# First edge layer of a graph network: gathering 96 wide normalised rows instead of 192 wide projected ones

**Trace summary.** How to read it: one execution, slowest core, us unless ns; L and a number is a source line. 1 busy time by engine, 2 the same in 40 slices (tenths; PEclk the granted TensorE clock), 3 DMA queues, 4 the chain that set the end, 5 groups by cost and what they waited for, 6 DMA issues and landing times. The chain is left out here.

```text
span 2364.9 us, 43959 instructions
## 1 busy us (share of the span) xinstructions
PE 1545.5 (65%) x8119; PEld 1147.3 (49%) x8119; DVE 1708.9 (72%) x6985; ACT 592.3 (25%) x1718; POOL 1701.0 (72%) x1794
## 2 busy tenths in 40 slices
PE   5566666666666666665776676666666666666675
PEld 4333433343343443343446666655566655566542
DVE  8777777777777777777657776777777777777767
ACT  5222222222222222222462212212221222212213
POOL 6777777777777777776457777777777777777733
PEclk8778888888888888887778888898888899988986
DMA  5333333333333333333034444444444444444421
GB/s 177 91 91 90 92 91 91 92 89 92 91 90 92 92 89 92 91 90 78 28 100 120 118 119 117 119 118 119 118 117 119 118 119 117 117 120 118 116 73 60
DMA packets 214454, 240.60 MB, mean 102 GB/s; under 512 B 97210, under 2 KB 165562, under 8 KB 214426
## 3 DMA queue, kind: packets, MB, share of 16 engines
q0 software_dynamic: 79872, 164.11, 28.0%
q1 hardware_dynamic: 134182, 76.07, 11.8%
q10 hardware_dynamic: 372, 0.12, 0.0%
HBM read 226.85 MB, written 13.26 MB: 102 GB/s over the span
## 5 line engine op out<-in xcount | busy, mean ns | idle before, releaser
L495 POOL DMA_INDIRECT rows<-table,indices x832 | 801.6, 964 | 258.6 <-issue 255.8
L543 POOL DMA_INDIRECT rows<-table,indices x832 | 793.2, 953 | 267.4 <-issue 243.3
L762 PE MATMUL ps<-onehot,msg 128*97 128x128 f32 x1664 | 290.4, 329 | 392.4 <-DVE sum_feat L1018 389.4
L762 PEld LDWEIGHTS ps<-onehot,msg 128*97 128x97 f32 x1664 | 234.4, 197 | 551.4 <-DVE sum_feat L1018 529.8
L668 ACT ACTIVATE ends<-ps,is_end 128x96 f32<-128x96 f32 x832 | 215.6, 342 | 829.8 <-PE ps L846 826.4
L752 PE MATMUL ps<-w_edge,stream 128*128 128x384 f32 x832 | 412.7, 633 | 0.0
L1106 DVE TENSOR_TENSOR_SCAN scanned<-stream,ps 96x512 f32<-96x512 f32 x208 | 252.8, 1215 | 198.3 <-PE ps L838 195.7
L990 DVE TENSOR_TENSOR pre<-rows,ps 128x768 f32<-128x768 f32 x208 | 198.5, 954 | 234.1 <-DMA rows<-table,indices 231.5
L838 PE MATMUL ps<-ident,rows 128*96 128x128 f32 x832 | 147.6, 305 | 278.5 <-DMA rows<-table,indices 277.7
L1085 DVE TENSOR_SCALAR onehot<-columns,dst_rel 128x128 f32<-128x128 f32 x832 | 248.8, 299 | 97.5 <-PE ps L854 91.9
L1009 DVE TENSOR_SCALAR onehot<-columns,dst_rel,gate 128x128 f32<-128x128 f32 x832 | 285.9, 344 | 31.7 <-DVE gate L999 16.3
(11 more groups left out here) (112 smaller groups left out, 1211.1 us busy)
## 6 DMA issues: line engine op xcount, KB each, us to landing
stream<-same_dst SPq DMA_DIRECT2D x208, 192.0 KB
rows<-table,indices POOLq DMA_INDIRECT x1664
stream<-in_edge_attr_t SPq DMA_DIRECT2D x208, 64.0 KB, 2.1
indices<-in_src_lanes SPq DMA_DIRECT2D x416, 2.0 KB, 1.7
table<-rows SPq DMA_DIRECT2D x13, 386.0 KB, 3.4
table<-pre SPq DMA_DIRECT2D x13, 384.0 KB, 2.5
stream<-inv_degree SPq DMA_DIRECT2D x13, 192.0 KB, 2.8
out<-x_nodes SPq DMA_DIRECT2D x13, 192.0 KB, 1.9
```

The lines of the kernel that those rows point to most:

```text
L495: nc.gpsimd.indirect_dma_start(rows[:, slot, j * ROW0:(j + 1) * ROW0], None, table0[:, :], bass.IndirectOffsetOnAxis(ap=indices[:, slot, j ...
L543: nc.gpsimd.indirect_dma_start(rows[:, slot, j * ROW1:(j + 1) * ROW1], None, table1[:, :], bass.IndirectOffsetOnAxis(ap=indices[:, slot, j ...
L762: last = nc.tensor.matmul(ps[0:D + 1, 4 + slot % 2, j * P:(j + 1) * P], msg[:, slot % 2, j, :], onehot[:, slot % 2, j, :], start=True, sto ...
```

**Starting point.**

- time, median of 3: 2356.19 us (2355.14 to 2358.79)
- span of the profiled execution: 2364.9 us
- GpSimd busy: 1701.0 us, 72%
- VectorE busy: 1708.9 us, 72%
- TensorE matmul busy: 1545.5 us, 65%
- ScalarE busy: 592.3 us, 25%
- 600 to 1110 us (first edge stage): TensorE, VectorE, GpSimd busy of 510 us: 321.61, 372.84, 387.17 us
- same stretch: granted TensorE clock, share of DMA: 0.83 of full speed, 0.36

**Reference program.**

```python
h = jnp.maximum(_layernorm(x, axis=-1), 0.0)
# layer 0
edge_input = jnp.concatenate([h[src], edge_attr], axis=-1)          # 96 + 32 wide
messages = _gelu(edge_input @ mW1 + mb1) @ mW2 + mb2
gates = jax.nn.sigmoid(_gelu(edge_input @ gW1 + gb1) @ gW2 + gb2)
aggregated = jax.ops.segment_sum(messages * gates, dst, num_segments=x.shape[0])
update = _gelu(jnp.concatenate([h, aggregated], axis=-1) @ uW1 + ub1) @ uW2 + ub2
x = x + _norm(h + update) * ln_g + ln_b
# layer 1: normalise again, sum and maximum of gathered rows per destination, two batch norms
```

**Modification.** The table holds the normalised 96 wide rows `h` themselves. The prologue computes statistics in batches, normalises into `h_nodes` and stores it. For each group of edges, TensorE now turns the gathered rows (4 transposes), ScalarE copies them above the 32 attribute rows in `stream`, and TensorE multiplies the 128 deep operand with the stacked weights, one product of 192 columns for each tile. The biases come in with VectorE's addition. The transposes for `h_feat` and the shift of `x` by `ln_b` move into the first edge steps, of which 16 instead of 8 are written out; the clearing of `max_feat` moves from VectorE ahead of the node update to GpSimd at the start. The bias `ub1` goes into the GELU of the update.

```diff
-        table0 = nc.dram_tensor("table0", (NPAD, ROW0), F32)
+        table0 = nc.dram_tensor("table0", (NPAD, D), F32)
...
-        w_table0 = sb("w_table0", [D + 1, ROW0])
-
-
-        w_edge = sb("w_edge", [P, GROUP, ROW0])
+
+        w_edge = sb("w_edge", [P, ROW0])
+        b_edge = sb("b_edge", [P, 2, ROW0])
...
+        BATCHES = ((0, 1), (1, 3), (3, 5), (5, 7), (7, 9), (9, 11), (11, 12), (12, NCH))
+
+        HF0 = 2
+
+        def turned_beside(at):
+
+            return at - HF0 if isinstance(at, int) and 0 <= at - HF0 < NCH else None
...
+            for c in range(NCH):
+                sp.wait_ge(prep_h, c + 1)
+                sp.dma_start(tile_rows(table0)[:, c * 4:c * 4 + 4, :], h_chunk_rows(c)).then_inc(prep_stored, 16)
...
-                sp.dma_start(stream[:, slot, 0:P], edge_attr_t[:, bass.ds(at * P, P)])\
+                sp.dma_start(stream[D:P, slot, :], edge_attr_t[:, bass.ds(at * CHUNK, CHUNK)])\
                   .then_inc(attr_loaded[slot], 16)
+                if isinstance(at, int) and at == RING - 1:
+                    sp.wait_ge(same_made, 1)
+                    sp.dma_start(same_dst.rearrange("(p t) -> p t", p=P), same).then_inc(same_stored, 16)
...
+            nc.gpsimd.memset(max_feat[:, :], 0.0).then_inc(maxima_zero, 1)
+
+            for b, (first, end) in enumerate(BATCHES):
+                tiles = slice(first * 4, end * 4)
+                pool.wait_ge(prep_stats, b + 1)
+                nc.gpsimd.tensor_scalar(node_eps[:, tiles], node_mv[:, tiles, 1], LN_EPS, None, ALU.add)\
+                  .then_inc(prep_eps, 1)
+                pool.wait_ge(prep_eps, b + 1)
+                nc.gpsimd.tensor_tensor(node_rstd[:, tiles], node_eps[:, tiles], power[:, tiles], ALU.pow)\
+                  .then_inc(prep_rstd, 1)
+
+            pool.wait_ge(prep_stored, 16 * NCH)
...
             def gather0(step):
                 at, slot, turn = step.item()
                 wait(pool, index_loaded[slot], (turn + 1) * 16)
-                wait(pool, pre_added, at - RING + 1)
+                wait(pool, rows_turned, at - RING + 1)
                 hold(pool, pool_passed)
                 for j in range(GROUP):
                     nc.gpsimd.indirect_dma_start(
-                        rows[:, slot, j * ROW0:(j + 1) * ROW0], None, table0[:, :],
+                        rows[:, slot, j * D:(j + 1) * D], None, table0[:, :],
                         bass.IndirectOffsetOnAxis(ap=indices[:, slot, j:j + 1], axis=0)).then_inc(gathered[slot], 16)
             walk_edges(pool, 0, gather0)
...
+            for b, (first, end) in enumerate(BATCHES):
+                act.wait_ge(prep_nmr, b + 1)
+                for c in range(first, end):
+                    for t in range(c * 4, c * 4 + 4):
+                        last = nc.scalar.activation(h_nodes[:, t, :], x_nodes[:, t, :], ACT.Relu,
+                                                    bias=node_nmr[:, t:t + 1], scale=node_rstd[:, t:t + 1])
                     last.then_inc(prep_h, 1)
-                if (c := step.item(3)):
-                    at, slot, turn = c
-                    wait(act, prep_product, at + 1)
-                    wait(act, prep_stored[slot], turn * 16)
-                    nc.scalar.activation(pre[:, slot, :].rearrange("p (b f) -> p b f", b=2),
-                                         ps[:, 2 + 2 * slot:4 + 2 * slot, 0:2 * ROW0], ACT.Copy).then_inc(prep_evac, 1)
-            walk_nodes(act, 3, prepare)
...
             def edges0(step):
+                if (c := step.item(0)):
+                    at, slot, turn = c
+                    wait(act, rows_turned, at + 1)
+                    wait(act, pre_product, at - RING + 1)
+                    nc.scalar.activation(stream[0:D, slot, :], ps[0:D, 6 + slot % 2, :], ACT.Copy).then_inc(rows_kept, 1)
                 if (c := step.item(1)):
                     at, slot, turn = c
                     wait(act, logits_done, at + 1)
...
                     nc.scalar.activation(gate_act[:, slot % 2, :, :], z[:, :, 1, :], ACT.Gelu).then_inc(gate_gelu, 1)
                     wait(act, summed, at - 1)
                     nc.scalar.activation(msg[:, slot % 2, :, 0:D], z[:, :, 0, :], ACT.Gelu).then_inc(msg_gelu, 1)
+                    if (n := turned_beside(at)) is not None:
+                        act.wait_ge(prep_turned, n + 1)
+                        nc.scalar.activation(h_feat[:, n * CHUNK:(n + 1) * CHUNK], ps[0:D, 6 + (slot + 1) % 2, :],
+                                             ACT.Copy).then_inc(prep_kept, 1)
             act.wait_ge(u1_ready, 1)
-            walk_edges(act, 1, edges0)
+            walk(act, NG, 1, RING, EARLY, edges0)
...
-                    for j in range(4):
-                        last = nc.tensor.matmul(ps[:, 2 + 2 * slot + j // 2, (j % 2) * ROW0:(j % 2 + 1) * ROW0],
-                                                h_chunk[:, slot, j * P:(j + 1) * P], w_table0[:, :],
-                                                start=True, stop=True)
-                    last.then_inc(prep_product, 1)
-            walk_nodes(pe, 2, prepare)
...
             def edges0(step):
                 if (c := step.item(0)):
                     at, slot, turn = c
-                    wait(pe, attr_loaded[slot], (turn + 1) * 16)
-                    wait(pe, pre_added, at - 1)
-                    for j in range(GROUP // 2):
-                        last = nc.tensor.matmul(
-                            ps[:, 2 * (slot % 2) + j, 0:2 * ROW0], stream[:, slot, 0:P],
-                            w_edge[:, 2 * j:2 * j + 2, :].rearrange("p t f -> p (t f)"), start=True, stop=True)
-                    last.then_inc(pre_product, 1)
+                    wait(pe, gathered[slot], (turn + 1) * 64)
+                    wait(pe, rows_kept, at - 1)
+                    if isinstance(at, int) and turned_beside(at - 1) is not None:
+                        pe.wait_ge(prep_kept, turned_beside(at - 1) + 1)
+                    for j in range(GROUP):
+                        last = nc.tensor.transpose(ps[0:D, 6 + slot % 2, j * P:(j + 1) * P],
+                                                   rows[:, slot, j * D:(j + 1) * D], ident[:, :])
+                    last.then_inc(rows_turned, 1)
                 if (c := step.item(2)):
                     at, slot, turn = c
                     wait(pe, msg_gelu, at + 1)
...
                         last = nc.tensor.matmul(ps[0:D + 1, 4 + slot % 2, j * P:(j + 1) * P], msg[:, slot % 2, j, :],
                                                 onehot[:, slot % 2, j, :], start=True, stop=True)
                     last.then_inc(summed, 1)
-            walk_edges(pe, 2, edges0)
+                if (c := step.item(0)):
+                    at, slot, turn = c
+                    wait(pe, attr_loaded[slot], (turn + 1) * 16)
+                    wait(pe, rows_kept, at + 1)
+                    wait(pe, pre_added, at - 1)
+                    for j in range(GROUP):
+                        last = nc.tensor.matmul(ps[:, 2 * (slot % 2) + j // 2, (j % 2) * ROW0:(j % 2 + 1) * ROW0],
+                                                stream[:, slot, j * P:(j + 1) * P], w_edge[:, :],
+                                                start=True, stop=True)
+                    last.then_inc(pre_product, 1)
+                    if (n := turned_beside(at)) is not None:
+                        pe.wait_ge(rows_kept, at)
+                        for j in range(4):
+                            last = nc.tensor.transpose(ps[0:D, 6 + (slot + 1) % 2, j * P:(j + 1) * P],
+                                                       h_nodes[:, n * 4 + j, :], ident[:, :])
+                        last.then_inc(prep_turned, 1)
+            walk(pe, NG, 2, RING, EARLY, edges0)
...
-                    nc.vector.tensor_copy(h_chunk[0:D, slot, :], ps[0:D, slot, :]).then_inc(prep_copied, 1)
-                    nc.vector.tensor_copy(h_nodes[:, bass.ds(at * 4, 4), :], h_tile[:, slot, :, :]).then_inc(prep_kept, 1)
-                    wait(dve, prep_copied, at + 1)
-                    nc.vector.tensor_copy(h_feat[0:D, bass.ds(at * CHUNK, CHUNK)], h_chunk[0:D, slot, :])\
-                      .then_inc(prep_kept, 1)
-            walk_nodes(dve, 2, prepare)
-
...
+            for b, (first, end) in enumerate(BATCHES):
+                for k, (begin, _) in enumerate(X_PIECES):
+                    if first <= begin < end:
+                        dve.wait_ge(x_loaded[k], 16)
+                for t in range(first * 4, end * 4):
+                    nc.vector.bn_stats(node_stats[:, t, :], x_nodes[:, t, :]).then_inc(prep_bn_stats, 1)
+                if b >= 1:
+                    first_norm(b - 1)
+                dve.wait_ge(prep_bn_stats, end * 4)
+                for t in range(first * 4, end * 4):
+                    last = nc.vector.bn_aggr(node_mv[:, t, :], node_stats[:, t, :])
+                last.then_inc(prep_stats, 1)
+            first_norm(len(BATCHES) - 1)
...
```

(202 more changed lines are left out.)

4 lines of the change are left out of this document (removed).

**Outcome.** The edit cost 14.4% of the run time.

The changed kernel takes 2697.42 us (2696.89 to 2700.0), the kernel before 2357.49 us beside it: 340 us more, a ratio of 1.144 with a 95% interval of 1.1424 to 1.1455. The forecast was slower, 2580 us, with a range up to 2665 us; the time lies above it.

What follows compares the result with a forecast made beforehand. The old first edge layer was taken as GpSimd-bound, the changed one as paced by a TensorE-VectorE loop. 2356 + 250 for the loop - 29 for prologue and node update gave about 2580 us, range 2470 to 2665.

Steps and rivals of the forecast that it cites:

- GpSimd's gathers bound the first edge stage, and a row of half the width makes them no shorter: First edge layer: gathers with issue gaps take 5.10 us per group; still 128 rows per instruction, so no shorter GpSimd time.
- Transposes and copy lie beside VectorE's part: First edge layer: the added four transposes and ScalarE copy per group fall beside VectorE's stretch of the loop.
- VectorE's part is 3.09 us: VectorE's stretch of the loop, from its addition to its last window addition, read as 804.41 to 807.50 us.
- The loop takes 6.3 us: Sums, product, then VectorE per group: 5.6 us at fastest, 6.57 us by means; 6.3 us taken.
- the pace of before was taken as 5.10 us: Old kernel's first edge layer: GpSimd's gathers and issue gaps, 1060.2 us over 208 groups of four tiles.
- 250 us more for the stage: First edge layer: 1.2 us more per group, times 208 groups, adds 250 us.
- Prologue and node update, 24 + 5 us less: Gathers begin at about 33 us instead of 57.15, 24 us less; some 5 us less before the node update.
- The way to not slower: Edge loop overlaps more than read, GpSimd's 5.10 us sets the pace: about 2327 us; chances faster 0.06, same 0.02.

**Why the direction was right and the size too small.**

**Main cause.** The change made the kernel 14.4% slower because TensorE now issues the sums of group n-2 ahead of the product of group n. The sums wait for VectorE's window additions of the step before, and VectorE's next addition waits for the product behind the sums; so sums, product, addition, one-hots and windows run one after the other for every group, as a loop. (The sums need the last one-hot matrix of the same step too, which ended only 0.20 us before the last window addition, at 809.75 and 809.95 us in one step of the changed kernel; by these rows a loop without the wait for the windows would be little shorter, which was not tested.) With only that order put back, and all the added work kept, the kernel took 2337.92 us in place of 2697.42 us, below the 2360.01 us of the kernel before beside it. With only that order put into the kernel before, it took 2844.8 us. Where the order is open, a group takes 5.05 us, the pace of GpSimd's four gathers; closed, it takes 6.80 us in the changed kernel.

**GpSimd's gathers bound the first edge stage, and a row of half the width makes them no shorter: right.** One took 954 ns after and 964 ns before; with the 0.30 us to the next one, four take 5.0 us. With the product back in front of the sums and the narrow rows kept, the stage ran at the old pace, 5.05 us per group, with 51 GB/s in place of 91: the bytes saved bought no time there.

**Transposes and copy lie beside VectorE's part: right.** With the transposes made twice the kernel took 2699.36 us against 2697.42 us. The copy was not changed by itself; in the changed kernel's trace one ends at 809.31 us, and the product that needs it starts at 811.82 us, behind the sums.

**VectorE's part is 3.09 us: right.** From the addition to the next sums it is 3.16 and 3.17 us in two steps read from the changed kernel, with the signal to TensorE in it.

**The loop takes 6.3 us: this step failed, in its term for sums and product.** The loop took 6.80 us. With 3.09 us for VectorE and 0.1 us of signals, 6.3 us leaves 3.11 us for sums and product. The mean durations of before, 1.40 us for the sums and 1.98 us for the product, are 3.38 us and gave 6.57 us already, and no row gave a reason to go below them; that choice is worth 0.27 us times 207, 56 us. The other 0.23 us, 48 us, go with the clock. The means were taken from a kernel in which a product was issued ahead, at a granted clock of 0.83 (600 to 1110 us). In the loop TensorE stands idle for VectorE 2.34 to 2.86 us ahead of the sums, the granted clock was 0.75, and sums and product are busy 1.68 and 2.06 us per group, 3.74 us in place of 3.38. (The loop grew by less than this, as some of that time is counted twice: the record of the sums lasts 1.11 or 2.02 us, and the product starts after 0.95 or 1.81 us.) Cutting the product into four matmuls with a weight load each, in place of two, did not lengthen it: at the high level it takes 1.46 us before and 1.47 us after, at the low level 2.77 us with either cut. Last, the pace of before was taken as 5.10 us and is 5.05 us, another 10 us. Forecast was 250 us more for the stage; the additions of the trace show 361.8 us.

The rows of three loops in a row show two levels of the clock: from the start of the sums to the start of the product it is 0.95 us or 1.81 to 1.82 us, and a product takes 1.47 or 2.77 us; one of 2.06 us lies between, as if the level changed inside it. The Trainium skill, "TensorE: Matmul & The Clock Gate", in "What's actually happening", states that in the kernels measured there the gate passed either half or all of the pulses, 1.2 or 2.4 GHz. The ratio of about 1.9 between the two durations agrees. The Trainium skill, on the same page, in "HAM oscillation — how this bites in real kernels", describes a kernel whose bursts of matmuls, with waits between them, start at the low level every time. Here some bursts of sums and product start low (at 802.84 and 810.00 us in the changed kernel's trace) and some high (at 817.79 us), so the trace agrees in part.

**Prologue and node update, 24 + 5 us less: somewhat too much.** The first gather went from 57.15 to 35.70 us and the first addition from 68.7 to 47.2 us, 21.5 us in place of 24. From the last addition to the end it is 10.3 us less between the two profiled executions, but this part varies: it is 1249.9 and 1246.6 us in the two profiled kernels with the old node update, and 1239.6, 1237.5 and 1244.5 us in the three with the new one. By the times, with the stage back at its old pace, the gain outside it was 22 us (2337.92 against 2360.01 us), not 29. What the clearing of the maxima gives was not isolated.

**The way to not slower** was that the loop would hide behind GpSimd's pace, at 2327 us. It did not happen; with the product issued ahead of the sums it does, at 2337.92 us.

**What to carry to other kernels.**

When a producer's work moves in an in-order engine's program, write down for each block what it waits for and who waits for it, and look for a ring of waits with one block in front of another only by the order of the program; such a ring adds up durations that no busy share shows. Here TensorE was 64% busy after and 65% before, and moving one block within its step was worth 360 us. If the ring holds TensorE, take its durations at both clock levels, and let the mean of the old kernel be the low end and not the middle: in the two kernels with a closed ring sums and product took 3.74 and 4.37 us per group, in the open one 3.38 us.

**What the runs showed of the hardware that was not expected.**

The closed loop with less TensorE work was the slower one. The kernel before, with only its sums moved ahead of the product, runs at 7.37 us per group and a granted clock of 0.69. The changed kernel, which has four transposes in VectorE's part of the loop, runs at 6.80 us and 0.75, and with eight transposes at 6.80 us and 0.82. Work on TensorE in an otherwise idle stretch went with a higher granted clock. From none to four transposes the sums and the product became shorter in all, from 4.37 to 3.74 us per group; from four to eight they did not (3.73 us), as the sums gained what the product lost, and the higher clock showed in the transposes (282 ns each in place of 328 ns). TensorE's idle time ahead of the sums was 3.22, 2.50 and 2.20 us per group in the three.

The first of these kernels also cuts the product in another way, two matmuls of 384 columns with one slot of weights each for four of 192. At the low level both cuts take 2.77 us, so the cut itself does not make the difference; whether it bears on how often the low level is granted, no run here separates from the transposes. With the product in front of the sums and four transposes, the granted clock was 0.92, and TensorE was busy in 67% of the stretch (333.51 of 500 us) where it was busy in 61% in the changed kernel (312.35 of 510 us).
